# GpSimd's bias additions for the residual tiles, placed behind other roots

### What does this kernel compute?

```python
x = x + attn_a(layernorm(x))      # circular binding, summed over the tokens
x = x + ffn(layernorm(x))
x = x + attn_b(layernorm(x))      # 16 heads; this and the next are where the change acts
x = x + ffn(layernorm(x))

# end of attn_b
resonance  = sigmoid((align - THRESH) * SHARP)
modulation = resonance * gate_q[..., :, None] * gate_k[..., None, :]
collapse   = einsum('bhts,bhsd->bhtd', modulation, v)
return collapse @ Wo + bo         # bo is the bias that GpSimd adds to the residual

# ffn: 8 experts of rank 16, the two best of each token
gate_logits = x @ Wg
topw, sel = top_k(gate_logits, 2); cw = softmax(topw) spread over the experts
h = einsum('td,edr->ter', x, A)
out = einsum('ter,erd->td', h * cw, B)
```

### Which lines change?

Tiles 0 and 1 get their addition first, as before. Tile 2's now stands behind root 0, tile 3's behind root 1. Tiles 4 to 11 keep theirs (behind root k - 1). Those of tiles 12 to 15 all stand behind root 11, so ahead of root 12. `KIN` is 12, `TC` is 16. Only the order of GpSimd's list is changed; no other engine's list is.

```diff
         g.wait_ge(wl.bbo, 16)
-        for k in range(4):
-            bo_add(k)
+        bo_add(0)
+        bo_add(1)
         for k in range(TC):
             norm_root(ffD.st, ffD.rt, mvD, rsD, nmD, k)
-            if 3 <= k < TC - 1:
+            if k < 2:
+                bo_add(k + 2)
+            elif 3 <= k < KIN - 1:
                 bo_add(k + 1)
+            elif k == KIN - 1:
+                for m in range(KIN, TC):
+                    bo_add(m)
```

### Where does the old version spend its time?

The page is one execution under the profiler, slowest core; times in us unless marked ns, Lnnn a source line. Parts: engine busy times, 40 slices in busy tenths (PEclk is TensorE's granted clock), DMA queues, the critical chain, the costliest instruction groups (busy, mean ns, idle before and its releaser), DMA issues.

```text
span 990.1 us, 19971 instructions; the slowest of 8 cores (978.8 to 990.1 us)
## 1 busy us (share of the span) xinstructions
PE 843.5 (85%) x6338; PEld 362.6 (37%) x6382; DVE 396.5 (40%) x759; ACT 661.4 (67%) x736; POOL 384.1 (39%) x434
## 2 busy tenths in 40 slices
PE   4479996869998886979999999999978999998773
PEld 2245452334444443433333333333323333333232
DVE  5753110055556552034334334333324554554234
ACT  4640011234454454679999999999987999999922
POOL 3332100055565653575646565544520121221021
PEclk9999997989999999989999999999999999999985
DMA  7597508212544451132222336422430223222202
GB/s 217 151 162 91 20 32 205 50 44 47 163 152 130 128 171 43 44 93 71 70 52 67 81 73 132 109 84 56 120 86 19 88 78 102 86 82 99 74 0 85
DMA packets 40904, 90.59 MB, mean 91 GB/s; under 512 B 14563, under 2 KB 15331, under 8 KB 39782
## 3 DMA queue, kind: packets, MB, share of 16 engines
q1 hardware_dynamic: 24662, 77.75, 26.7%
q0 software_dynamic: 16144, 11.57, 8.8%
HBM read 82.63 MB, written 17.70 MB: 101 GB/s over the span
## 4 chain that ended last, share of the span: by engine, by line
PE 61%; DMA 9%; issue 8%; DVE 6%; ACT 6%; POOL 5%; DVEq 3%; SPq 1%; ACTq 0%; POOLq 0%; another core or an unknown queue 0%
PE pP L719 13%; PE pP L1135 12%; PE pA L1119 4%; PE pP L1119 4%; PE pB L1119 4%; PE pA L924 3%; ACT xt L1676 3%; DMA xt<-x 3%; PE pP L859 3%; DVEq L1273 2%; DMA xt<-rn 2%; PE pB L940 2%; DMA rn<-rT 2%; PE pP L712 1%; PE pB L908 1%
## 5 line engine op out<-in xcount | busy, mean ns | idle before, releaser
L1676 ACT ACTIVATE xt<-pA 128x1024 bf16<-128x1024 f32 x171 | 180.8, 1057 | 9.9 <-PE pA L1119 9.1
L1676 ACT ACTIVATE xt<-pP 128x1024 bf16<-128x1024 f32 x170 | 179.5, 1056 | 11.0 <-PE pP L1119 10.5
L1676 ACT ACTIVATE xt<-pB 128x1024 bf16<-128x1024 f32 x171 | 180.7, 1057 | 8.9 <-PE pB L1119 8.4
L1135 PE MATMUL pP<-xt,act 128*64 128x512 bf16 x1024 | 161.5, 395 | 1.5 <-ACT xt L1676 1.2
L719 PE MATMUL pP<-fmA,Wb 128*64 128x512 bf16 x768 | 100.5, 382 | 8.2 <-issue 7.6
L502 POOL TENSOR_TENSOR rr<-rr,mhalf 128x16 f32<-128x16 f32 (+1 forms) x24 | 93.7, 3905 | 23.2 <-DVE graw L1404 15.2
L536 POOL TENSOR_TENSOR handle<-act 128x512 bf16<-128x512 bf16 x48 | 53.4, 1113 | 111.5 <-DVE act L1426 111.5
L1426 DVE TENSOR_SCALAR act<-pP,qkb 128x512 bf16<-128x512 f32 x48 | 36.0, 751 | 105.7 <-PE pP L719 105.7
L1119 PE MATMUL pB<-act,act 64*128 64x512 bf16 x342 | 66.8, 386 | 9.4 <-ACT xt L1676 5.6
L382 POOL TENSOR_SCALAR veps<-mvD 128x1 f32<-128x1 f32 x16 | 3.6, 224 | 181.2 <-DVE mvD L1494 127.0
L1135 PEld LDWEIGHTS pP<-xt,act 128*64 128x64 bf16 x1024 | 36.9, 108 | 98.1 <-issue 98.1
(11 more groups left out here) (201 smaller groups left out, 1266.3 us busy)
## 6 DMA issues: line engine op xcount, KB each, us to landing
xt<-x SPq DMA_DIRECT2D x32, 512.0 KB, 6.0
xb<-xt SPq DMA_DIRECT2D x16, 512.0 KB, 6.9
xt<-rn SPq DMA_DIRECT2D x16, 512.0 KB, 5.9
xt<-rn SPq DMA_DIRECT2D x32, 256.0 KB, 4.2
scf<-rn SPq DMA_DIRECT2D x64, 128.0 KB, 3.4
xt<-xb SPq DMA_DIRECT2D x12, 512.0 KB, 3.6
y<-xt SPq DMA_DIRECT2D x12, 512.0 KB, 2.6
act<-bWk SPq DMA_DIRECT2D x8, 512.0 KB, 5.1
```

Of the source, the lines that this page charges most:

```text
L1135: mm = t.matmul(pS[64 * a:64 * a + 64, :], act1[:, 1024 * sc + 128 * hp + 64 * a: 1024 * sc + 128 * hp + 64 * (a + 1)], RB[:, 1024 * (i % ...
L1676: s.activation(RB[:, 1024 * (i % 4):1024 * (i % 4) + 1024], score_ps(i)[:], AF.Sigmoid, bias=-THRESH * SHARP, scale=SHARP).then_inc(at.sg, 1)
```

### How long did it take before?

| what | value |
|---|---|
| median of 3 runs | 990.7 us (987.51 to 990.77) |
| profiled execution, its own time | 991.65 us |
| span of its slowest core (core 0) | 990.1 us |
| spans of the eight cores | 978.8 to 990.1 us |
| busy, share of the span | PE 85%, ScalarE (ACT) 67%, VectorE (DVE) 40%, GpSimd (POOL) 39% |
| `bo_add` on GpSimd | 16 of 2.35 us, the first at 715.0 us, the last at 966.7 us |
| VectorE idle at `wo_add`, ended by a `bo_add` | 7.9 us in 2 waits (tiles 13, 14), 3.4 us in 1 (tile 15) |
| last sigmoid of the attention ends | 941.8 us |

### What was expected?

The prediction took the two touched places to bound the kernel while they last, with ScalarE bounding the attention behind the first. 4.3 + 0.5 + 4.8 = 9.6 us, so 990.7 to 981.1 us, range 977.5 to 985.5.

### Did it help?

The kernel now needs 1.3% less time.

The kernel after took 977.64 us (median of five runs), the kernel before 990.7 us. The ratio of the two is 0.9869, with a 95% interval of 0.984 to 0.9898: about 13 us less, 10 to 16 us by the interval. Forecast were 981.1 us, 9.6 us less. The medians are over all runs; the ratios leave out disturbed runs, in which the cores of a die worked at a lower granted clock.

What follows compares the result with a forecast made beforehand.

Steps and rivals of the forecast that it cites:

- the first place: Inside the attention: root 0 stands behind tile 2's load and two additions; TensorE's 4.26 us wait goes, 4.3 us kept.
- the end: After the attention: tiles 13 to 15 wait for late additions, 11.3 us; of these 4.8 us come back.
- 0.5 us for the clock: Around the stall inside the attention the clock sags; 0.5 us added to the gain for it.
- a smaller stall on other cores: Inside the attention: other cores may have a smaller first stall, hence the range's upper bound of 985.5 us.
- the three waits: After the attention: tiles 13, 14 and 15 wait for additions behind the preceding tile's root: 3.95, 3.96 and 3.4 us.
- the first two waits: Waits for tile 13's and 14's additions, 3.95 and 3.96 us; tile 15's products could start only some 0.7 us earlier.
- the third wait: VectorE's wait for tile 15's addition, 3.4 us; it holds TensorE's 4.74 us gap before 970.81 us, which comes back.
- The unchanged pace of the last router tiles: At the kernel's end: the last three router tiles follow at the same pace as before.
- The way to a slower kernel: Tile 14's load lands after the attention, two additions hold root 12, 4.7 us: 995 us; chance of slower 0.02.
- Both terms: The gains forecast: inside the attention 4.3 us plus 0.5 us for the clock, after it 4.8 us.
- A clock that is better all through: Follow-up rival, no chance given: better clock carried from attention to end; end 39 us or less, time 983 or less.

### Why was the prediction right, and where it was off?

The main cause first. GpSimd makes the layer norm's root and adds Wo's bias to the residual in one list, and in two places a bias addition that nobody needed yet, or that could have been done long before, stood between a tile's statistics and what the other engines waited for. Putting the additions elsewhere in the list took 6.1 us out of the stretch inside the attention and 7.1 us out of the end, measured over 16 cores without and 24 with each part (70.2 to 64.1 us and 41.7 to 34.6 us; the part at the end over kernels that have it whole). Each stretch keeps its gain when the other place is undone, which is what shows the cause. With only the first place changed the kernel took 986.0 us, with only the second 985.06 us, with both 977.64 us, and with neither 990.7 us (993.06 us in the runs beside the two kernels with one place alone).

**The first place: the mechanism was right, the size too small.** I had said: root 0 stands behind the load of tile 2 and two additions; TensorE's wait of 4.26 us goes away whole, and stays away, because ScalarE bounds the attention behind it; plus 0.5 us for the clock. Shown: with one of the two additions put back, TensorE waits 1.8 us in the mean, with both 4.2 us, with none of them it doesn't wait for that row. And the 155.1 us of attention behind are the same in all kernels. I had allowed for a smaller stall on other cores; it is 4.00 to 4.46 us on the eight, so all gain alike. But the stretch shrank by 6.1 us, 1.9 us more than TensorE's wait, and not 0.5 us more. The rest is what the wait leaves behind. ScalarE, which bounds the attention, shows it; two of its rows on core 0 of the kernel before, each a sigmoid that had to wait for a score tile:

```profile
747.25 1.02 ACT L1676 ACTIVATE xt<-pP 128x1024 bf16<-128x1024 f32 x1 [4.41 <-PE pP L1119]
...
750.30 1.02 ACT L1676 ACTIVATE xt<-pB 128x1024 bf16<-128x1024 f32 x1 [1.09 <-PE pB L1119]
```

The first wait is TensorE's own. The second comes 3 us later: the first eight output products behind the wait took 1.52 us, the next eight 1.03 us, and the granted clock from 745 to 755 us was 0.83 of 2.4 GHz. On the eight cores this second wait is 1.09 to 1.71 us, 1.5 us in the mean, and the first 4.5 us. Both are gone on all 24 cores with the early root, and 4.5 + 1.5 us is the 6.1 us nearly whole. That the second goes with the clock is borne out by the kernel with tile 2's addition put back ahead of root 0: the three cores that kept a granted clock of 1.00 there don't have it, the five at 0.83 do. I had seen the sag of the clock and priced it at a third.

**The end: this is the step that failed.** I had said that TensorE is nearly full up to 965.1 us, that its products for tile 15 could start only some 0.7 us earlier, and that of the three waits only what the third holds, a gap of 4.74 us, comes back: 4.8 us. Measured are 7.1 us in the mean, and 7.0 to 7.4 us between cores that did the products for tiles 12 and 14 at the full clock (40.8 us without the part, 33.4 to 33.8 us with it). I had read this on core 0 alone, and core 0 was one of two cores that did tile 14's products at a lower clock, in 4.90 us; on the six others they took 3.62 us. Tile 14's products on core 0 before, and the same place on core 7 before:

```profile
954.92 4.90 PE L1145 MATMUL pA<-Wb,act 128*128 128x512 bf16 x15
```

```profile
953.87 3.62 PE L1145 MATMUL pA<-Wb,act 128*128 128x512 bf16 x16
954.30 1.29 DVE L1461 TENSOR_TENSOR xt<-pB,xt 128x512 f32<-128x512 f32 x2 [3.95 <-POOL xt L541]
958.94 1.24 ACT L1572 ACTIVATE handle<-xt,nmD,rsD 128x1024 bf16<-128x1024 f32 x1 [3.73 <-POOL nmD L386]
960.33 0.61 PE L712 MATMUL pP<-ident,handle 128*128 128x128 bf16 x8 [2.36 <-ACT handle L1572]
960.77 3.62 PE L1145 MATMUL pB<-Wb,act 128*128 128x512 bf16 x16
```

There TensorE wasn't full: on core 7 its transposes of tile 13 waited 2.36 us for the row that ScalarE scales, and this row was late because VectorE had waited for GpSimd's addition for tile 13. So on most cores the first two waits carried ahead of tile 15's products too.

On every core they carried behind these products as well, where I had given the whole gap to the third. With tile 15's addition alone put back behind root 14 the kernel took 985.15 us in a single run, and from tile 15's products to tile 13's router sigmoid it took 10.65 us on all eight cores, against 7.80 us with the whole change and 12.33 us before. So of these 4.5 us the third wait is 2.85 us, and the first two 1.7 us, by an earlier root 14; with the 2.5 us ahead of tile 15's products they make 4.2 us.

On the one core of the kernel after that was as slow as core 0 before in tile 14's products (core 3, 4.95 us), the two sizes came out: products 14 to 15 went from 6.54 to 5.71 us, 0.8 us where I had said 0.7, and from there to tile 13's router sigmoid from 12.33 to 7.80 us, 4.5 us where I had said 4.74. Even then the sum should have had both, 5.5 us, and I left the 0.7 out.

**The unchanged pace of the last router tiles** held: from tile 13's to tile 15's router sigmoid 9.0 to 9.3 us before, 8.5 to 9.0 us after, 0.3 us less in the mean.

**The way to a slower kernel** needed tile 14's load to land after the attention. It landed by 920.5 us on the slowest core, 11.5 us before the attention's last sigmoid, and nothing came of it.

**Two errors of one sign.** Both terms were too small, by 1.3 and 2.3 us, and the measured 977.64 us lies inside the range only since that was 8 us wide: 0.14 us above its lower end. That the time fell inside owes something to luck. A clock that is better all through was a rival; it is refuted by the kernel with the first place alone, whose end stretch didn't shrink (42.0 us, before 41.3 us).

### What carries over to other kernels?

Where one engine's list mixes short results that others wait for with long work that has slack, put the short ones first, and give the long work the idle time further ahead. An addition of 2.35 us ahead of a root cost up to 3.2 us here, and the last four additions, in GpSimd's idle time ahead of the attention's end, cost nothing that the traces show: the attention around them took the same 155.1 us.

When a term rests on "this engine is full there", look at the same stretch on the other cores, and at the granted clock: a core at a lower clock hides waits that the others pay. And a wait that ends is worth more than its length where it leaves its engine at a lower clock.

### What did the runs show of the hardware?

**VectorE stands while GpSimd adds.** Behind root 1, GpSimd's addition for tile 3 now runs at the same time as VectorE's scaling of tile 1. Core 0 after, GpSimd's row and VectorE's:

```profile
736.91 2.35 POOL L541 TENSOR_TENSOR Wb<-Wb 128x1024 f32<-128x1024 f32 x1
```

```profile
737.06 2.75 DVE L1472 TENSOR_SCALAR handle<-xt,mvD,rsD 128x1024 bf16<-128x1024 f32 x1 [0.83 <-POOL nmD L386]
```

The scaling took 2.75 us in place of 0.81 and ended 0.55 us behind the addition's end (739.81 and 739.26 us); on all eight cores it took 2.74 to 2.75 us. Where an addition ends during the scaling, as with the scaling of tile 3 on core 0 before (the addition ends at 787.60 us, the scaling runs from 787.29 us), it takes 0.86 us and again ends 0.55 us behind. VectorE's additions that read PSUM ran at 0.69 us beside such an addition as without one. The Trainium skill (SBUF — State Buffer, "Who interferes with whom") says that one pair of SBUF ports is shared by VectorE and GpSimd and is an exclusive lock; the trace agrees in that the scaling never ends before the addition does, though it then ends in 0.55 us, less than its own 0.81. It cost nothing here, since TensorE asks for that row later.

**The same work at two clocks.** TensorE's output products for tile 12 start 2.96 us (core 3) and 2.99 us (core 5) behind the start of the last sigmoid, with the same work ahead of them. The stretch of tile 12's products on core 3 and on core 5 of the kernel after, with the columns start and end, length, busy time of PE, PEld, DVE, ACT and POOL (instructions), granted clock, DMA share, GB/s:

```profile
934.92:940.20 5.28, 5.28 (x17) 2.09 (x18) 0.69 (x1) 0.00 (x0) 0.00 (x0) 0.68 0.00 0
```

```profile
936.73:940.30 3.57, 3.57 (x17) 1.66 (x18) 0.69 (x1) 0.00 (x0) 0.00 (x0) 1.00 0.00 0
```

The granted clock averages 0.68 of 2.4 GHz on the one, partly at 1.2 GHz, and 1.00 on the other, and 1.7 us lie between them. Cores with slow products for tile 12 were 2 of 8 before, 4 of 8 after, and 3 to 6 of 8 in the experiments. Nothing in the changed order explains which, and it stays open. At the full clock the 16 products start 3.45 us ahead of the next ones, 215.6 ns each. The Trainium skill (TensorE: Matmul & The Clock Gate, "Wait — 56ns, not 53.3ns?") has 215.7 ns at 512 columns for a warm array; by that the trace agrees.
